# Lower weight halves subtracted by VectorE at a stage's end, and a layer norm chain split between two stages

### What is the reference?

```python
x = x + 0.5 * _L0_ffn_ref(_layernorm(x), ...)   # soft mixture of experts: rmsnorm, logits, two softmaxes, experts
x = x + _L0_attn_ref(_layernorm(x), ...)        # causal attention, 16 heads
x = x + 0.5 * _L0_ffn_ref(_layernorm(x), ...)   # the same soft mixture again
x = x + 0.5 * _L1_ffn_ref(_layernorm(x), ...)   # top-2 of 8 experts for each sequence
x = x + _L1_attn_ref(_layernorm(x), ...)        # causal attention, 16 heads, low-rank k and v
x = x + 0.5 * _L1_ffn_ref(_layernorm(x), ...)

def _layernorm(x, axis=-1, eps=1e-05):
    m = jnp.mean(x, axis=axis, keepdims=True)
    v = jnp.var(x, axis=axis, keepdims=True)
    return (x - m) / jnp.sqrt(v + eps)
```

### What does the change do?

GpSimd's three subtractions of the attention's lower weight halves go to VectorE, at the end of the first top-k stage, ahead of the last sequence's output sum. The second soft mixture's norm chain is split: in the first attention's drain (its slots after the last scores) the chain is run for the 28 tiles of the first seven sequences, with the slot's copies and sum between the two parts of the chain; the chain for the last four tiles runs in the dispatch phase, after z of the first sequence, with the subtraction of the first turned tile in its middle. The statistics' buffers become shared by both phases. The first soft mixture keeps one chain for all tiles.

```diff
+        ready = slice(0, TT * (B - 1))
+        def leads_at(b, k, slot):
+            return alibi and b == B - 1 and k == slot
...
+                    if leads_at(b, k, PAIRS):
+                        norm_root(core, act, core.st, ready, s_var, s_root, 2)
...
+                def turns_and_output(b, k):
+                    turn_copy(b, k - 1, 2)
+                    turn_copy(b, k - 1, 4)
+                    add_output(b, k - 3)
+
                 def slot(b, k, work):
+                    if leads_at(b, k, PAIRS):
+                        dve.wait_ge(s_stat, TT * (B - 1))
+                        norm_chain(core, dve, link, core.st, ready, s_var, s_root, 2, rms=True,
+                                   meanwhile=lambda: turns_and_output(b, k))
+                        return
...
-        st = stats_buffers(core, ctx, pre + "_st")
+        st = core.st
+        rest_tiles = slice(TT * (B - 1) if led else 0, NT)
...
-                norm_chain(core, dve, Links(dve, s_chain), st, ALL, s_var, s_root, 1, rms=True)
...
-                normed(0, 0)
-                zt_low(0, 0)
-                normed(1, 1)
+                link = Links(dve, s_chain)
+                if led:
+                    normed(0, 0)
+                    norm_chain(core, dve, link, st, rest_tiles, s_var, s_root, 1, rms=True,
+                               meanwhile=lambda: zt_low(0, 0))
+                    normed(1, 1)
...
-                norm_root(core, act, st, ALL, s_var, s_root, 1)
...
+                if led:
+                    zt_high(0, 0)
+                    norm_root(core, act, st, rest_tiles, s_var, s_root, 1)
...
-                def last():
-                    if att is not None:
-                        pool.wait_ge(s_wh, 5)
-                        pool.wait_ge(s_full, 4)
-                        for at, full in ((1, att.kv[:, 0]), (2, att.kv[:, 1]), (0, wq)):
-                            nc.gpsimd.tensor_tensor(att.w_split[:, at, 1], full, att.w_split[:, at, 0].bitcast(F32),
-                                                    ALU.subtract).then_inc(s_wl, 1)
...
+                def last():
+                    if att is not None:
+                        dve.wait_ge(s_wh, 5)
+                        dve.wait_ge(s_full, 4)
+                        for at, full in ((1, att.kv[:, 0]), (2, att.kv[:, 1]), (0, wq)):
+                            nc.vector.tensor_tensor(att.w_split[:, at, 1], full, att.w_split[:, at, 0].bitcast(F32),
+                                                    ALU.subtract).then_inc(s_wl, 1)
+                    add_out(B - 1, 1)
```

More of the change, by code:

```diff
@@ L71, in __init__ @@
         self.sums = self.sb("sums", [P, B])
+        self.st = stats_buffers(self, None, "st")
         self.logit, self.prob, self.best = (self.sb(name, [HALF, 2, E_MOE]) for name in ("logit", "prob", "best"))
@@ L775, in soft_moe @@
         slots_hi, slots_lo = slots_of_pair(core.pair_hi), slots_of_pair(core.pair_lo)
-        dispatch(core, pre, w, spare, combine_t, slots_hi, slots_lo, half_inv, w1_first)
+        dispatch(core, pre, w, spare, combine_t, slots_hi, slots_lo, half_inv, w1_first, att is None)
         core.end_phase()
@@ L792, in load_expert, with dispatch @@
                  w["w2"][e].rearrange("(k p) d -> p k d", p=P)).then_inc(done, 16)
-def dispatch(core, pre, w, spare, combine_t, slots_hi, slots_lo, half_inv, w1_first):
+def dispatch(core, pre, w, spare, combine_t, slots_hi, slots_lo, half_inv, w1_first, led):
     nc, x, ident, bank = core.nc, core.x, core.ident, core.bank
@@ L953, in step @@
                         invert(b, s)
-                normed(0, 0)
-                zt_low(0, 0)
-                normed(1, 1)
+                link = Links(dve, s_chain)
[4 more added lines that the diff above has]
+                    normed(1, 1)
+                else:
+                    norm_chain(core, dve, link, st, rest_tiles, s_var, s_root, 1, rms=True)
+                    normed(0, 0)
+                    zt_low(0, 0)
+                    normed(1, 1)
                 steps(step, dve.Fori)
@@ L994, in step @@
                             zt_high(b + 1, 1 - s)
-                zt_high(0, 0)
+                if led:
+                    zt_high(0, 0)
+                    norm_root(core, act, st, rest_tiles, s_var, s_root, 1)
+                else:
+                    norm_root(core, act, st, rest_tiles, s_var, s_root, 1)
+                    zt_high(0, 0)
                 steps(step, act.Fori)
@@ L1735, in first @@
                         nc.gpsimd.tensor_scalar(wq, wq, DH ** -0.5, None, ALU.mult).then_inc(s_qs, 1)
-                def last():
-                    if att is not None:
-                        pool.wait_ge(s_wh, 5)
-                        pool.wait_ge(s_full, 4)
-                        for at, full in ((1, att.kv[:, 0]), (2, att.kv[:, 1]), (0, wq)):
-                            nc.gpsimd.tensor_tensor(att.w_split[:, at, 1], full, att.w_split[:, at, 0].bitcast(F32),
-                                                    ALU.subtract).then_inc(s_wl, 1)
-                steps(first, step, last, pool.Fori)
+                steps(first, step, lambda: None, pool.Fori)
             @block.tensor
@@ L2029, in step @@
                         copy_mix(1)
+                def last():
[6 more added lines that the diff above has]
+                    add_out(B - 1, 1)
                 dve.sem_inc(s_x, 2)
-                steps(first, step, lambda: add_out(B - 1, 1), dve.Fori)
+                steps(first, step, last, dve.Fori)
     core.end_phase()
```

### What does the profiler show before the change?

How to read it: one execution, slowest core, us unless ns; L and a number is a source line. 1 busy time by engine, 2 the same in 40 slices (tenths; PEclk the granted TensorE clock), 3 DMA queues, 4 the chain that set the end, 5 groups by cost and what they waited for, 6 DMA issues and landing times. The chain is left out here.

```text
span 2017.4 us, 40904 instructions
## 1 busy us (share of the span) xinstructions
PE 1879.2 (93%) x13345; PEld 1472.4 (73%) x13345; DVE 1748.6 (87%) x5201; ACT 1454.4 (72%) x3817; POOL 149.6 (7%) x132
## 2 busy tenths in 40 slices
PE   4999889999999999979998796999999999999698
PEld 3877767777777777757878584677777777777477
DVE  6877799999999999967786798999999999999787
ACT  3547378888788888756563784878888878888587
POOL 0003300000000000000030331000000000000032
PEclk9999999999999999989999898999999999999799
DMA  2002100000000000000020330000000000000122
GB/s 70 1 1 65 59 9 4 12 9 4 12 7 7 12 7 7 1 22 1 0 63 34 84 84 26 12 4 9 9 4 12 9 4 12 7 7 1 43 84 84
DMA packets 68938, 45.50 MB, mean 23 GB/s; under 512 B 9280, under 2 KB 61584, under 8 KB 68752
## 3 DMA queue, kind: packets, MB, share of 16 engines
q1 hardware_dynamic: 68752, 43.15, 7.6%
HBM read 32.56 MB, written 2.10 MB: 17 GB/s over the span
## 5 line engine op out<-in xcount | busy, mean ns | idle before, releaser
L523 ACT ACTIVATE a_prob<-a_prob,a_neg_max 128x512 f32<-128x512 f32 (+3 forms) x1024 | 572.0, 562 | 221.1 <-DVE a_neg_max L617 221.1
L617 DVE CUSTOM_DVE_ANT_0 a_prob<-bank,a_rel 128x512 f32<-128x512 f32 (+3 forms) x1024 | 430.6, 488 | 0.1
L438 PE MATMUL bank<-ident,a_prob 128*128 128x128 f32 x2560 | 374.8, 277 | 11.8 <-ACT a_pt L528 4.8
L438 PEld LDWEIGHTS bank<-ident,a_prob 128*128 128x128 f32 x2560 | 290.2, 141 | 97.9 <-ACT a_pt L528 39.4
L646 DVE TENSOR_SCALAR a_prob<-a_prob,a_inv 128x512 f32<-128x512 f32 (+3 forms) x1024 | 314.9, 383 | 4.5
L455 PE MATMUL bank<-a_pt,a_v 128*64 128x512 f32 (+3 forms) x2048 | 304.3, 439 | 0.0
L455 PEld LDWEIGHTS bank<-a_pt,a_v 128*64 128x64 f32 x2048 | 135.8, 136 | 153.2 <-issue 119.7
L528 ACT COPY a_pt<-bank 128x512 f32<-128x512 f32 x384 | 219.0, 571 | 4.0 <-PE bank L438 4.0
L523 ACT ACTIVATION_READ_ACCUMULATOR a_prob<-a_prob,a_neg_max 128x1 f32 x1024 | 198.8, 194 | 0.0
L399 PE MATMUL bank<-a_k_pair,a_q_pair 64*128 64x512 f32 (+3 forms) x1024 | 180.7, 345 | 4.3 <-DVE a_k_pair L633 4.3
L624 DVE COPY a_pt<-bank 128x512 f32<-128x512 f32 x256 | 175.4, 685 | 5.7 <-PE bank L438 5.7
(11 more groups left out here) (303 smaller groups left out, 3723.9 us busy)
## 6 DMA issues: line engine op xcount, KB each, us to landing
t_w<-in_L_ffn_w SPq DMA_DIRECT2D x64, 256.0 KB, 3.7
early<-in_L_ffn_w SPq DMA_DIRECT2D x32, 256.0 KB, 3.1
a_xt_seq<-pair_hi SPq DMA_DIRECT2D x64, 64.0 KB, 1.8
a_xt_seq<-pair_lo SPq DMA_DIRECT2D x64, 64.0 KB, 1.9
x_tokens<-in_L_attn_x SPq DMA_DIRECT2D x4, 512.0 KB, 6.8
out<-x_tokens SPq DMA_DIRECT2D x8, 256.0 KB, 2.4
early<-in_L_attn_w_qkv SPq DMA_DIRECT2D x2, 512.0 KB, 4.5
a_wo<-in_L_attn_w_out SPq DMA_DIRECT2D x2, 512.0 KB, 5.4
```

The source lines that it names most:

```text
L438: ins = pe.transpose(turn_to[c][:, col:col + P], prob[:, ring, u, src:src + P], ident[:])
L523: nc.scalar.activation(tile, tile, ACT.Exp, bias=neg_max[:, ring, o:o + 1], scale=-1.0, accum_out=total[:, ring, o:o + 1]).then_inc(s_e, 1)
L617: nc.vector.tensor_tensor_reduce(out=prob[:, ring, u, at:at + size], in0=score_at(u, i), in1=rel[:, T - size:T], scale=-slope, scalar=-MAS ...
```

### How fast was the old version?

| what | value |
|---|---|
| median of 3 runs | 2021.91 us (2018.77 to 2023.32) |
| profiled execution | 2019.31 us, its span 2017.4 us |
| TensorE (matmul) busy | 1879.2 us, 93% |
| VectorE busy | 1748.6 us, 87% |
| ScalarE busy | 1454.4 us, 72% |
| GpSimd busy | 149.6 us, 7% |

### What was expected?

The prediction took TensorE to wait for VectorE at two places. Net gains of 3 us (top-k stage) and 2.1 us (second soft mixture), with near zero drain cost, sum to 5.1 us off 2021.9: 2016.8 us, range 2012.5 to 2020.5.

### Did it help?

Run time went down by 0.56%.

The changed kernel took 2010.91 us (median of 4 executions, 2010.35 to 2012.45), the kernel before 2022.16 us (4 executions, 2018.77 to 2023.32): ratio 0.9944, 95% interval 0.9933 to 0.9956. The change makes the kernel faster. The spans of the two profiled executions differ by less, 2017.4 and 2009.4 us. A second comparison, with 5 executions of the changed kernel beside 15 of the kernel before, gave 2011.64 and 2019.16 us, ratio 0.9961 (0.9947 to 0.9974).

The account below looks back on a forecast made before the run.

Parts of the forecast that it names:

- the long loop step: End of the first top-k stage, where GpSimd subtracts: the step lasted 17.88 us; some 5.2 us expected back.
- The stage's end comes 2.2 us later: First top-k stage: three subtractions on VectorE before the last output sum cost about 3.7 us, 1.4 fitting into idle time.
- 2.1 us: Net gain at the second soft mixture's start: z of the first sequence 3.4 us sooner, about 1.3 us lost again.
- Cost of the moved chain in the drain: First attention's drain: first half, about 1.8 us, fits 2.08 us idle, second half a longer stretch; cost near zero.

### Why the prediction fell short

The forecast was 5.1 us, 2016.8 us with a range of 2012.5 to 2020.5; the measured 2010.91 us lie below it. The direction and the mechanism were right. Two steps failed: the gain from the long loop step was put at 5.2 us and measured 6.1 to 6.2, and the sum started from 2021.9 us, the median of three executions, where three later sets of the same kernel, 41 executions in all, gave medians of 2019.1 to 2019.5. Each of the smaller terms was off in the same direction.

The main cause of the gain is the end of a collision between GpSimd and VectorE in the top-k loop. While GpSimd subtracted three weights of 1024 columns there, 2.6 to 2.9 us each, VectorE's operations with two inputs in the main on-chip memory waited until a whole GpSimd operation was over: a single column took 2.08 us instead of 0.22, a weight remainder 2.77 instead of 0.75, four more remainders 4.65 instead of 2.49. These three waits make 6.04 us (in the kernel with the chain split alone). TensorE waited about 2 us twice for VectorE's results, and behind the second wait its clock fell to 1.2 GHz (0.89 to 0.91 of 2.4 GHz over the step in three traces with the collision, 1.00 in the changed kernel). With the subtractions moved alone the kernel took 2013.71 us against 2019.51, and the step between the fifth and the sixth sum fell from 18.26 to 12.25 us; with the same work left on GpSimd but released after the seventh sum it fell as well, to 12.14. The other part of the gain, 2.4 to 2.5 us, is the earlier start of the second soft mixture. The Trainium skill, page "SBUF — State Buffer", section "Who interferes with whom", says that the two engines share a port pair as an exclusive lock for a whole instruction, and that a VectorE operation with two inputs in that memory contends with a GpSimd operation that reads it. The trace agrees: the 2.08 us operation ended within 0.02 us of GpSimd's second subtraction, and VectorE's statistics, with one input, kept their 1.00 us beside GpSimd.

Step by step:

- "Some 5.2 us back" from the long step. The excess over the step before it was read as 5.75 us and cut by half a microsecond for causes other than the collision. The runs show 6.1 to 6.2 us: next to nothing had another cause, and the undisturbed step, 11.70 us, is itself shorter than the neighbour of 12.13 that it was held against.
- "The stage's end comes 2.2 us later" by VectorE's three subtractions. Right: they took 1.22 us each, and the last sum came 1.93 us later in one pair of traces and 2.09 in another.
- "2.1 us" at the start of the second soft mixture, 3.4 won and 1.3 lost. Measured 3.4 won and 0.9 to 1.0 lost, so 2.4 to 2.5. The second half of the four-tile chain was sized by the row operations of the wide chain; on four columns they take 0.16 or 0.17 us, not 0.18 to 0.35.
- Cost of the moved chain in the drain: near zero, as said. The copy behind it still started on time, with 0.39 us of its 2.08 us of idle time left. ScalarE's table load for the square root, 1.28 us, fell into its idle time too: 1.52 us of it were still left before the next copy.

So the touched stretches gave 6.5 to 6.6 us where 5.1 were forecast, and the long step alone makes 0.9 to 1.0 of that miss of 1.4 to 1.5. The measured 2010.91 us lie 5.9 under the forecast of 2016.8. The terms explain 1.5 of it. The base explains 2.4 to 2.9: the kernel before took 2019.51, 2019.16 and 2019.06 us in three later sets of 15, 15 and 11 executions, while the changed kernel, timed again, took 2011.64. Neither miss alone leaves the range: the right terms on the old base give 2015.3 us, the old terms on a base of 2019.2 give 2014.1. The last 1 to 2 us stay open. Against 15 executions of the kernel before the change gives 7.5 us, ratio 0.9961 with an interval from 0.9947 to 0.9974, a microsecond more than the touched stretches. That this is scatter is likely but not shown: the spans of two pairs of traces differ by 8.0 and 6.2 us, on either side of it, and 0.9 us of the first pair's difference lies in a stretch where a second trace of the kernel before is as quick as the changed kernel.

Left open too: three kernels in which GpSimd subtracts and the chain is split (GpSimd at the old place, late, or in pieces) needed 38.0 to 38.3 us from the last top-k stage's start to its first sum, at a granted clock of 0.83; the kernel before, the changed one and the one with the subtractions moved alone needed 39.8 to 40.1, at 0.78 or 0.79. The change does not touch that stage, and no run tells why.

### What carries over to other kernels?

Idle GpSimd is no free place for elementwise work while VectorE reads two operands from the main on-chip memory, or rounds a weight (2.62 us beside GpSimd instead of 0.49): each GpSimd operation of 2.6 to 2.9 us held up one VectorE operation by about 2 us, and with TensorE waiting behind it 8.2 us of such work cost 6 us. What counts is whether TensorE waits: in the changed kernel GpSimd still holds up VectorE for shorter times, and TensorE is busy all through the step. If the work can wait, put it where VectorE does neither, as the statistics and the output sum there kept their times, or give it to VectorE next to an idle stretch; cutting it into pieces lowered the cost in the loop from 6.3 to 3.7 us and did not remove it there. By the times of the whole kernel the three ways are not told apart: 2010.91 and 2011.64 us on VectorE, 2011.14 late on GpSimd, 2011.8 in pieces, the last two with 1.8 to 2 us gained in the last top-k stage for a reason that is not known.

A chain at the start of a phase whose inputs are ready earlier, all but the last, is worth splitting into an idle stretch of the phase before. What counts is what stands between the first and the second tile afterwards: eight short operations hid behind TensorE and ScalarE there, five did not.

A forecast of a quarter of a per cent needs a base of more than three executions: the kernel before ranged from 2014.09 to 2023.32 us, and its median from 2019.06 to 2022.16.

### What did the runs show of the hardware that was not expected?

GpSimd loses in the collision too: three subtractions took 7.0 us where VectorE had nothing in their way, 8.2 us in the collision, and 17.5 us in 24 pieces, with a median of about 0.90 us for a piece that took 0.46 at the least. VectorE's remainders lost 0.27 us each beside the pieces. That fits two engines that take turns, each waiting for the other after every short piece; the traces show the times, not the turns.
